# Splitting a shared expert's work four and four around the routed experts

### What is the reference?

```python
# layer 0, feed-forward, on u = layernorm(x)
shared_enc = gelu(u @ sW1 + sb1) @ sW2 + sb2            # 512 wide, for every token
weights = softmax(u @ gW + gb)                          # 15 routed experts, 256 wide
gated = top 3 of weights, each kept at its own weight
x = x + tanh(g_ffn[0]) * (shared_enc + sum_e gated[e] * expert_e(u) + u)
# layer 1
x = x + tanh(g_xattn[1]) * attention(layernorm(x), ctx)  # 8 heads, 64 keys
idx = top_k(u[:, 0, :] @ Wr + br, 2)                     # 2 of 8 experts for each batch
x = x + tanh(g_ffn[1]) * mean over idx of gelu(u @ W1 + b1) @ W2 + b2
```

### Which lines change?

EARLY, the number of shared quads ahead of the experts, goes from six to four, and the third block computes four. The scratch of the table of places moves from uT, which now has to keep the normalised rows of four quads, to hc. In the third block the shared calls of ScalarE and VectorE are interleaved for four quads as they were in the first. In layer 1 the calls of the three engines come in a new order; the calls themselves are the same.

```diff
-        moved = uTf[:, 0:NT * K0 * (E0 - 1)].rearrange("p (c e) -> p c e", e=E0 - 1)
+        moved = hcf[:, 0:NT * K0 * (E0 - 1)].rearrange("p (c e) -> p c e", e=E0 - 1)
...
-        EARLY = NQ - 2
+        EARLY = NQ - 4
...
                 for c in range(4):
                     shared_hidden(EARLY, c, pe)
-                shared_outputs(EARLY, 0, pe, late_mix, first=True)
-                shared_outputs(EARLY + 1, 1, pe, late_mix, last=True)
-                shared_back(EARLY + 1, 1, pe, late_mix)
+                for g in range(EARLY, NQ):
+                    shared_outputs(g, g % 2, pe, late_mix, first=(g == EARLY), last=(g == NQ - 1))
+                shared_back(NQ - 1, 1, pe, late_mix)
...
-                for g in range(EARLY, NQ):
+                for g in range(EARLY, EARLY + 2):
                     for c in range(4):
                         shared_gelu(g, c, act, late_mix)
-                shared_copy(EARLY, 0, act, late_mix)
-                shared_copy(EARLY + 1, 1, act, late_mix)
+                for g in range(EARLY, NQ):
+                    if g + 2 < NQ:
+                        shared_gelu(g + 2, 0, act, late_mix)
+                    shared_copy(g, g % 2, act, late_mix)
+                    if g + 2 < NQ:
+                        for c in range(1, 4):
+                            shared_gelu(g + 2, c, act, late_mix)
...
-                for g in range(EARLY, NQ):
+                for g in range(EARLY, EARLY + 2):
                     shared_split(g, g % 2, dve, s_link, late_mix)
                 for g in range(EARLY, NQ):
+                    if g + 2 < NQ:
+                        shared_split(g + 2, g % 2, dve, s_link, late_mix)
                     shared_add(g, g % 2, dve)
...
                 combine(0)
                 first_norm(0)
                 scales(0)
-                less_maximum(0)
                 combine(1)
-                probabilities(0)
                 first_norm(1)
                 scales(1)
+                less_maximum(0)
+                probabilities(0)
+                combine(2)
+                first_norm(2)
+                scales(2)
                 add_attention(0)
                 second_norm(0)
                 second_scales(0)
                 less_maximum(1)
-                combine(2)
-                first_norm(2)
-                scales(2)
                 probabilities(1)
```

The rest of the new order is of this kind on all three engines. On TensorE the calls from attention_output(7) to the end are, before and after:

```diff
-                outputs(7)
                 attention_output(7)
-                outputs(8)
                 transpose_rows(6)
+                outputs(6)
                 hidden(10)
-                hidden(11)
-                router_scores(6)
-                outputs(9)
-                transpose_rows(7)
-                outputs(10)
-                router_scores(7)
-                hidden(12)
+                outputs(7)
+                router_scores(6)
+                hidden(11)
+                outputs(8)
+                transpose_rows(7)
+                outputs(9)
+                router_scores(7)
+                hidden(12)
+                outputs(10)
+                hidden(13)
                 outputs(11)
-                hidden(13)
+                hidden(14)
                 outputs(12)
-                hidden(14)
+                hidden(15)
                 outputs(13)
-                hidden(15)
                 outputs(14)
                 outputs(15)
```

More of the change, by code:

```diff
@@ L1861, in piles, with width, xu, batches @@
             return ap[:, 0:ap.shape[1] // TQ * width(u)].rearrange("p (t d) -> p t d", t=width(u))
+        UNITS = [(TQ * n, TQ) for n in range(NQ)]
+        NU = len(UNITS)
+        unit_of = {t // TPB + k: u for u, (t, w) in enumerate(UNITS) for k in range(w // TPB)}
+        def width(u):
+            return UNITS[u][1]
+        def xu(u):
+            return X[:, UNITS[u][0]:UNITS[u][0] + width(u), :]
+        def batches(u):
+            return range(UNITS[u][0] // TPB, (UNITS[u][0] + width(u)) // TPB)
+        def piles(ap, u):
+            return ap[:, 0:ap.shape[1] // TQ * width(u)].rearrange("p (t d) -> p t d", t=width(u))
         Yg = [AT[:, 1024 + NK * D * k:1024 + NK * D * (k + 1)].rearrange("p (c d) -> p c d", d=D) for k in range(2)]
@@ L2050, in _ @@
                 transpose_probabilities(0)
-                attention_output(0)
                 transpose_tokens(1)
                 scores(1)
+                attention_output(0)
+                transpose_tokens(2)
+                scores(2)
+                transpose_probabilities(1)
+                attention_output(1)
                 transpose_rows(0)
-                transpose_probabilities(1)
-                transpose_tokens(2)
                 router_scores(0)
-                attention_output(1)
@@ L2059, in _ @@
-                scores(2)
+                transpose_probabilities(2)
+                attention_output(2)
                 hidden(0)
+                transpose_tokens(3)
                 hidden(1)
                 transpose_rows(1)
+                scores(3)
                 router_scores(1)
-                transpose_tokens(3)
+                transpose_tokens(4)
+                scores(4)
+                transpose_probabilities(3)
                 outputs(0)
-                scores(3)
-                transpose_probabilities(2)
@@ L2068, in _ @@
[L2068 to L2074, removed]
                 attention_output(3)
                 transpose_rows(2)
+                hidden(2)
+                transpose_tokens(5)
+                router_scores(2)
+                outputs(1)
+                transpose_rows(3)
+                transpose_probabilities(4)
@@ L2077, in _ @@
+                scores(5)
+                hidden(3)
+                attention_output(4)
+                hidden(4)
+                transpose_tokens(6)
+                router_scores(3)
                 outputs(2)
[L2078 to L2081, removed]
+                transpose_probabilities(5)
+                hidden(5)
+                scores(6)
                 outputs(3)
-                attention_output(4)
@@ L2084, in _ @@
[L2084 to L2090, removed]
                 transpose_rows(4)
-                attention_output(5)
                 hidden(6)
                 hidden(7)
+                attention_output(5)
+                router_scores(4)
                 transpose_tokens(7)
                 transpose_probabilities(6)
-                router_scores(4)
@@ L2098, in _ @@
                 outputs(4)
                 scores(7)
-                outputs(5)
                 attention_output(6)
                 transpose_rows(5)
-                outputs(6)
+                outputs(5)
                 hidden(8)
+                transpose_probabilities(7)
                 router_scores(5)
                 hidden(9)
-                transpose_probabilities(7)
+                attention_output(7)
+                transpose_rows(6)
+                outputs(6)
+                hidden(10)
@@ L2108, in _ @@
                 outputs(7)
-                attention_output(7)
+                router_scores(6)
+                hidden(11)
                 outputs(8)
-                transpose_rows(6)
-                hidden(10)
-                hidden(11)
-                router_scores(6)
+                transpose_rows(7)
                 outputs(9)
-                transpose_rows(7)
-                outputs(10)
                 router_scores(7)
                 hidden(12)
+                outputs(10)
+                hidden(13)
@@ L2195, in _ @@
                 stage_tokens(1)
+                normalise(2)
+                stage_tokens(2)
+                exponentials(1)
+                exponentials(2)
+                stage_probabilities(1)
                 second_normalise(0)
-                exponentials(1)
                 high_half(0)
-                normalise(2)
-                stage_probabilities(1)
-                stage_tokens(2)
+                stage_probabilities(2)
+                normalise(3)
                 second_normalise(1)
+                stage_tokens(3)
                 gelu(0)
-                gelu(1)
                 high_half(1)
+                normalise(4)
+                exponentials(3)
                 hidden_high(0)
[L2207 to L2217, removed]
                 stage_tokens(4)
@@ L2220, in _ @@
                 second_normalise(2)
+                exponentials(4)
+                gelu(1)
                 high_half(2)
-                exponentials(4)
+                hidden_high(1)
                 normalise(5)
@@ L2225, in _ @@
                 second_normalise(3)
+                high_half(3)
+                gelu(2)
+                hidden_high(2)
                 stage_probabilities(4)
+                gelu(3)
+                hidden_high(3)
+                normalise(6)
                 exponentials(5)
-                high_half(3)
-                normalise(6)
+                gelu(4)
                 stage_tokens(6)
                 second_normalise(4)
```

(91 more changed lines are left out.)

### What did one profiled run look like?

How to read it: one execution, slowest core, us unless ns; L and a number is a source line. 1 busy time by engine, 2 the same in 40 slices (tenths; PEclk the granted TensorE clock), 3 DMA queues, 4 the chain that set the end, 5 groups by cost and what they waited for, 6 DMA issues and landing times. The chain is left out here.

```text
span 526.1 us, 10165 instructions
## 1 busy us (share of the span) xinstructions
PE 389.0 (74%) x2720; PEld 270.8 (51%) x2720; DVE 383.5 (73%) x1324; ACT 259.4 (49%) x559; POOL 272.4 (52%) x315
## 2 busy tenths in 40 slices
PE   1488699896888266998999999966243596676883
PEld 1163487674666122344888888722133365454652
DVE  1979849798398868474777777876477879888862
ACT  1579654333044342342777767722223545357752
POOL 3147400567772777740344444457777777760122
PEclk9877869876895558799999999979555555558888
DMA  7790000011110114402788888612121331240322
GB/s 210 198 304 3 6 5 6 32 50 62 52 54 16 51 50 131 125 30 50 146 179 176 181 169 181 145 50 55 50 54 53 90 97 50 54 141 23 111 93 80
DMA packets 68189, 47.54 MB, mean 90 GB/s; under 512 B 40187, under 2 KB 61771, under 8 KB 68139
## 3 DMA queue, kind: packets, MB, share of 16 engines
q1 hardware_dynamic: 55755, 22.93, 18.1%
q0 software_dynamic: 9952, 22.96, 16.1%
q10 hardware_dynamic: 2432, 1.05, 0.7%
HBM read 15.93 MB, written 18.62 MB: 66 GB/s over the span
## 5 line engine op out<-in xcount | busy, mean ns | idle before, releaser
L611 POOL DMA_INDIRECT sorted_rows<-hc,pos x96 | 95.1, 991 | 67.3 <-DVEq L1102 39.3
L1926 POOL DMA_INDIRECT AT<-expert_rows,places x96 | 92.1, 960 | 32.2 <-issue 28.0
L1751 POOL DMA_DIRECT2D expert_rows<-AT x62 | 44.2, 714 | 70.3 <-ACT AT L1835 69.8
L1828 ACT ACTIVATE AT<-bank,WE 128x256 f32<-128x256 f32 x124 | 52.1, 470 | 26.9 <-PE bank L1772 26.9
L1785 PE MATMUL bank<-WE,hcT 128*128 x248 | 50.6, 222 | 0.6 <-DVE hcT L1806 0.6
L1786 PE MATMUL bank<-WE,hcT 128*128 x248 | 48.8, 223 | 0.0
L1787 PE MATMUL bank<-WE,hcT 128*128 x248 | 47.8, 219 | 0.0
L1806 DVE SCALAR_TENSOR_TENSOR hcT<-AT,hcT 128x512 f16<-128x512 f32 x62 | 43.0, 693 | 2.1
L1805 DVE TENSOR_SCALAR hcT<-AT 128x512 f16<-128x512 f32 x62 | 26.5, 427 | 22.8 <-ACT AT L1828 22.8
L1934 POOL DMA_DIRECT2D out<-X x16 | 11.5, 722 | 41.0 <-DVE X L2375 41.0
L479 ACT ACTIVATE MT<-bank,cols 128x512 f32<-128x512 f32 x24 | 16.4, 687 | 29.5 <-PE bank L445 25.2
(11 more groups left out here) (319 smaller groups left out, 1199.3 us busy)
## 6 DMA issues: line engine op xcount, KB each, us to landing
expert_rows<-AT POOLq DMA_DIRECT2D x62, 128.0 KB, 2.7
hcT<-ME SPq DMA_DIRECT2D x32, 129.0 KB, 2.1
out<-X POOLq DMA_DIRECT2D x16, 128.0 KB, 2.4
sorted_rows<-zeros SPq DMA_DIRECT2D x15, 128.0 KB, 1.8
sorted_rows<-hc,pos POOLq DMA_INDIRECT x96, 2.2
AT<-expert_rows,places POOLq DMA_INDIRECT x96, 2.5
WE<-in_L_ffn_rW SPq DMA_DIRECT2D x1, 1024.0 KB, 9.7
WE<-in_L_ffn_rW SPq DMA_DIRECT2D x2, 512.0 KB, 8.5
```

What stands on the lines that cost most here:

```text
L611: nc.gpsimd.indirect_dma_start(out=sorted_rows, out_offset=bass.IndirectOffsetOnAxis(ap=pos[:, n * NK + c:n * NK + c + 1], axis=0), in_=u1 ...
L1751: pool.dma_start(expert_rows[bass.ds(b * BLK, BLK), :].rearrange("(t q) d -> q t d", q=P), ys[k]).then_inc(x_st[k], 16)
L1828: ins = nc.scalar.activation(hf[par][:, s], HB[par][:, s], ACT.Gelu, bias=bias[c], scale=UN1)
L1926: nc.gpsimd.indirect_dma_start(out=y[:, c, :], out_offset=None, in_=expert_rows, in_offset=bass.IndirectOffsetOnAxis(ap=places[:, at:at + ...
```

### How fast was the old version?

| what | value |
|---|---|
| median of 3 runs | 529.12 us (527.58 to 531.24) |
| the profiled execution's own time | 527.93 us |
| its span in the trace | 526.1 us |
| busy: PE / DVE / ACT / POOL | 74% / 73% / 49% / 52% |
| granted TensorE clock, 220 to 240 us | 1.00 |
| the same, 370 to 380 us | 0.50 |
| the same, 440 to 460 us | 0.50 |
| VectorE busy, 370 to 380 us | 2.88 us |
| VectorE busy, 380 to 400, 400 to 420, 420 to 440 us | 16.03, 14.95, 16.65 us |

### What did the forecast say?

Bounds: ahead of the experts, TensorE's six shared quads and SyncE's row-load issue; behind them, GpSimd's gathers, with VectorE at 17.88 of 20 us. Sum -4.9 + 1 + 4.7 - 2 = -1.2 us, so 528.0 us, range 520 to 536.

### Faster or slower?

Change in run time: +0.51%.

The changed kernel took 532.92 us, the median of 17 runs, against 530.90 us of the kernel before in the same series. The ratio is 1.0051, 95% interval 1.0029 to 1.0073: slower by half a per cent, about 2.7 us. Ratios, and differences of means further down, leave out the few executions that took over 1.5% longer than the fastest of the same kernel. So the two traces differ by 7.2 us of span and not all of that is the change. A second trace of the changed kernel, from the experiments, has a span of 530.8 us and is used beside the first.

A forecast was written before the change was run, and what follows sets the result against it.

The forecast's parts named there:

- The wait: Behind the experts: the third unit's gathers, waiting for the first combine, start 4.7 us late, carried to the end.
- The early gain: Ahead of the experts: without two shared quads the stage ends with the load issue, 242.2 instead of 247.1; gain 4.9 us.
- a cold clock: At the experts' start: TensorE, idle some 8 us before, may start at the 0.50 clock; charged 1 us.
- Layer 1 in less time, under the new order: VectorE has 9 us less for the same work; new order absorbs most, may shorten the tail: -3 to +4, taken -2.
- the compression: Behind the experts: VectorE has 9 us less for the same work, out of some 20 us idle there.

### Why was the prediction wrong?

The prediction was 528.0 us from 529.12, a gain of 1.2 us. The change costs 0.51% (0.29 to 0.73), about 2.7 us, and the median was 532.92 us. The measured time lies inside the range given, 520 to 536 us, but on the other side.

**The main cause of the measured outcome** is a wait of GpSimd, which fetches the experts' rows with 96 indirect transfers (gathers), 12 for each of eight units of 512 tokens, into two buffers in turn. VectorE combines a unit's rows into the running sum and so frees its buffer. The first combine stands behind all the late shared quads on VectorE. With two late quads it ended at 368.7 us, before GpSimd had issued the gathers of the first two units (378.5 us); with four it ends at 382.6 us, and the third unit's gathers, which reuse the first unit's buffer, wait 4.16 us for it (5.12 us in a second trace). The gathers follow each other with 0.30 us gaps after that, so the delay stays: from first to last they took 125.8 and 126.2 us instead of 121.1. Some 3.9 and 4.8 us of this is the wait beyond the usual gap; the rest is gathers that took slightly longer one by one. The test was a third buffer for the gathered rows. Two kernels were compared that differ only in it (both also have 42 extra matmuls ahead of the experts, which by themselves brought nothing): with the third buffer the gathers took 122.4 instead of 126.0 us and the kernel was 3.1 us (plus or minus 2.0) faster. That is as large as the whole loss of 2.7 us, and both kernels with a third buffer came out level with the kernel before (1.0004 and 0.9974 times its time, both intervals include 1). The loss itself is small: in a second series the changed kernel was at 1.0015 (0.9979 to 1.0050).

**The wait, predicted at 4.7 us: right in kind, and in size partly by luck.** It did come and was carried to the end. But the prediction took the start of the third unit's gathers to be 377.5 us, where the trace has the 24th gather (377.56 to 378.5 us). The 25th, the first of the third unit, came at 378.82, so the same sum should have given 382.2 - 378.8 = 3.4 us. Measured beyond the usual gap of 0.30 us: 3.9 and 4.8 us.

**The early gain, predicted at 4.9 us less 1 us for a cold clock: a step that failed.** The prediction held that the two shared quads taken from ahead of the experts' stage shorten the kernel by as much as the stage then starts earlier. The start did move: with four early quads the first expert matmul started 6.95 us behind the first row load instead of 11.61, which is 4.7 us earlier. The end moved less. With the two early quads taken out and nothing added late, the kernel was 1.9 us faster, with an interval from -4.3 to +0.5. Between two kernels with four late quads in the old order, one with four early quads and one with six, the difference was 0.4 us, plus or minus 2.9. What the traces show in its place are the loads of the experts' rows: TensorE waited 2.4 us for late rows, 0.4 us before, while SyncE, which issues the loads, waited for no free buffer. It was not mainly the clock: with 42 extra matmuls, which kept TensorE busy and brought full clock at the start of the stage in the profiled execution, the kernel was no faster (+0.4 us, plus or minus 1.7), and its waits for late rows rose from 1.2 to 3.3 us. (TensorE's idle stretch was 13.5 us, and not some 8 as predicted.)

How much of the 3.9 us is lost stays open, and single traces do not tell. From the first row load to the first gather the changed kernel took 111.2 and 110.2 us, the kernel before 111.8 us, which would leave 0.6 to 1.6 us. But the one trace of the kernel before has the fastest loads of all nine: the last 58 of them took 88.0 us there and 90.4 to 93.6 us everywhere else, in another kernel with six early quads too (91.9 us, with 115.4 us from first load to first gather).

**Layer 1 in less time, under the new order, predicted at -3 to +4 us and taken as -2: mis-sized, and the second step that failed.** The stretch behind the gathers took 58.6 and 58.2 us instead of 56.7, so +1.5 to +1.9 us. About 0.8 us of it is VectorE's last combine, which starts 2.7 us behind the last gather instead of 1.9. The rest may be scatter: with two late quads and the old order the stretch was once 58.8 us. The order itself does in part what the prediction hoped. With the four and four split alone and the old order the kernel took 539.47 us, 1.64% over the kernel before, and VectorE, which started layer 1 some 14 us later, stayed behind the gathers to the end: its last combine started 6.3 us behind the last gather, and the stretch behind the gathers was 61.7 us. In the new order VectorE has caught up by the third unit. The order thus gives back some 3 us there and perhaps 6 us in all, but this makes up for the compression and leaves no gain.

**The two failed steps together** can be sized from timed runs. They were put at -3.9 - 2 = -5.9 us. The change cost 2.7 us, and without the wait the kernel was 3.1 us faster, so all the rest came to about -0.4 us, give or take 2.3 (an estimate, as the two numbers come from different series). How this is split between the two steps is not settled.

**The sum again**, by stretches of the traces, second trace of the changed kernel against the one before: load to gather 110.2 - 111.8 = -1.6 us, gathers 126.2 - 121.1 = +5.1, behind them 58.2 - 56.7 = +1.5, together +5.0; the first trace gives -0.6 + 4.7 + 1.9 = +6.0. The timed difference is 2.7 us, and the trace of before was one of its faster executions, with the fast loads just named. So these differences overstate the loss, most likely in the first stretch.

### What carries over to other kernels?

Work moved from one side of a stage to the other pays only if the stage can end earlier, so ask what feeds it (here the row loads, at 1.52 to 1.61 us each, against some 1.52 us that TensorE took for a block where it hardly waited) and not only what starts it. Work put ahead of the first consumer of a double-buffered stream caused no wait here as long as the first consume ended before the second buffer was full; beyond that the whole stream was late by the rest, and a third buffer bought it back. Before such a move, compare the end of the first consume with the start of the third fill: here there were 10.1 us of slack (368.7 against 378.8 us), and with two more quads the combine ended 13.9 us later, which leaves 3.8 us of the 3.9 measured. And look at which engine is behind once the stream is late: with the order of calls left as it was, VectorE and not the gathers set the end, and the loss was 8.7 us instead of 2.7. Whether the first combine, which stands behind all the late quads here, could be placed between them was not tried.

### What was not expected of the hardware?

In the traces, raising TensorE's clock from 0.50 to 1.00 in the first 5 us of a stage of a hundred microseconds, and from 41 to 60 matmuls in one 5 us window, did not make the stage shorter (98.2 us from first to last expert matmul, against 97.6). The 62 transposing row loads were issued almost back to back in every kernel, without a wait for a free buffer from the fifth on, and yet not at one pace: the last 58 took from 88.0 to 93.6 us, or 1.52 to 1.61 us each. In the traces of the kernel before and of the changed kernel the last one was issued at the same time after the start of the program within 0.1 us, although the fifth load had come 3.6 us earlier in one (247.64 and 244.02 us); in the other traces it was issued between 331.65 and 337.96 us, so this looks like coincidence. What sets the pace of the loads was not isolated.
